# Graph attention in one-tile groups: batches of eight tiles, with new instruction orders on every engine

### What is the reference?

```python
N_NODES, D, EDGES = 6250, 256, 106250        # the nodes' self loops are among the edges

def gnn(features, indices, W_layer, b_layer, w_a1, b_a1, w_a2, b_a2):
    h = features @ W_layer.T + b_layer
    a1 = (h @ w_a1.T + b_a1)[:, 0]
    a2 = (h @ w_a2.T + b_a2)[:, 0]
    row, col = indices[0], indices[1]
    v = leaky_relu(a1[row] + a2[col], negative_slope=0.01)
    m = segment_max(v, row, num_segments=n)
    ev = exp(v - m[row])
    s = segment_sum(ev, row, num_segments=n)
    att = ev / s[row]
    return segment_sum(att[:, None] * h[col], row, num_segments=n)

x = x + gnn(layernorm(x), edge_index, ...)
```

### What does the change do?

Groups become single tiles, and the list of the attention is padded to 880 tiles. Eight tiles form a batch, and a ring holds the rows of five batches in quads of four. The exponential is no longer taken on the grid: the running maximum of eight tiles is one scan, every edge's own offset and shift come from a product of the one-hot tile with two columns, and the edge's weight is put into the one-hot by ScalarE. The table's rows carry a column of ones, so that the product with the rows also sums the weights. A batch's spread, its exponentials and its weighing lie in three successive periods; each engine has an order of its own for the halves of these steps. Matrices of the tile's block and of its nodes' `a1` are prepared when the records are loaded.

```diff
@@ -56,7 +56,7 @@
     return Cut(g, k, steps * un, steps * un * g, steps * un * g + 2, un, steps)
-CUT_A = cut(4, 8)
+CUT_A = cut(1, 40)
 CUT_B = cut(1, 22)
 HB = 64
 MB = HB + NB
@@ -67,8 +67,11 @@
 XP = 544
 XN = EC - XP
 ROW = 264
-LOW = -1.0e30
-FLOOR = 1.0e20
+LOW = -(2.0 ** 100)
+AW = 264
+GT8 = 8
+RING = 5
+BODY = 10
 SLOPE = 0.01
 SC = 16
@@ -520,197 +523,277 @@
...
+def gather_quads(pool, table, rows, records, s_pass, s_rows, s_out):
+    ring = RING * 2
+    for q in range(CUT_A.NT // 4):
+        s = q % ring
+        if q >= ring:
+            pool.wait_ge(s_out, (q - ring + 1) * 4)
+            pool.sem_inc(s_pass, 1)
+        for j in range(4):
+            pool.indirect_dma_start(
+                out=rows[:, s * 4 + j, :], out_offset=None, in_=table,
+                in_offset=bass.IndirectOffsetOnAxis(ap=records[:, q * 4 + j, 0:1], axis=0)).then_inc(s_rows[s], 16)
 def attention(nc, m):
...
+        rows = cx.sb("rows", [P, RING * GT8, ROW])
+        key = cx.sb("key", [P, NT + 2 * GT8], BF16)
+        lanes = cx.sb("lanes", [P, P, GT8], BF16)
+        miss = [cx.sb(f"miss{b}", [P, P, GT8], BF16) for b in range(RING)]
+        low = cx.sb("low", [P, P], BF16)
+        hotT = [cx.sb(f"hotT{b}", [P, 4 * P]) for b in range(2)]
+        hot_w = [cx.sb(f"hot_w{b}", [P, P]) for b in range(4)]
+        cmax = [cx.sb(f"cmax{b}", [P, GT8]) for b in range(2)]
+        top = [cx.sb(f"top{b}", [P, GT8]) for b in range(2)]
+        tn = cx.sb("tn", [P, GT8])
+        dm = [cx.sb(f"dm{b}", [P, GT8]) for b in range(2)]
+        scale = [cx.sb(f"scale{b}", [P, GT8]) for b in range(2)]
+        z = cx.sb("z", [P, GT8])
+        lk = cx.sb("lk", [P, GT8])
+        arg = [cx.sb(f"arg{b}", [P, GT8]) for b in range(2)]
+        weight = [cx.sb(f"weight{b}", [P, GT8]) for b in range(2)]
+        minus = [cx.sb(f"minus{b}", [P, GT8]) for b in range(2)]
+        ps_a = [cx.pb(f"ps_a{b}", [P, 4, P]) for b in range(2)]
+        ps_o = [cx.pb(f"ps_o{b}", [P, D + 1]) for b in range(4)]
+        ps_e = cx.pb("ps_e", [P, GT8, 2])
+        both = m.both
...
+        def earlier(i, n, by):
+            return (i, n - by) if n >= by else (i - 1, n - by + BODY)
...
+            def spread(i, n, h):
+                g = i * BODY + n
+                b, s = n % RING, n % RING * 2 + h
+                wait(pe, s_hotT, g * 2 + (h - 1))
+                pe.wait_ge(s_miss, g + 1)
+                pe.wait_ge(s_rows[s], (i * (BODY // RING) + (n // RING + 1)) * 64)
+                for j in range(4):
+                    k = h * 4 + j
+                    nc.tensor.matmul(ps_a[h][:, j, :], miss[b][:, :, k], low[:], start=True, stop=False)
+                    a2 = rows[:, s * 4 + j, D + 1:D + 2].to_broadcast([P, P])
+                    ins = nc.tensor.matmul(ps_a[h][:, j, :], a2, m.ident[:], start=False, stop=True)
+                ins.then_inc(s_bc, 1)
+            def weigh(i, n, h):
+                s = n % RING * 2 + h
+                for j in range(4):
+                    t = (i * BODY + n) * GT8 + (h * 4 + j)
+                    pe.wait_ge(s_hot_w, t + 1)
+                    wait(pe, s_acc, t - 3)
+                    nc.tensor.matmul(ps_o[j][:], hot_w[j][:], rows[:, s * 4 + j, 0:D + 1], start=True, stop=True)\
+                        .then_inc(s_out, 1)
+            def each(i, n):
+                g = i * BODY + n
+                pe.wait_ge(s_hotT, g * 2 + 2)
+                pe.wait_ge(s_negm, g + 1)
+                wait(pe, s_arg, g)
+                for j in range(GT8):
+                    ins = nc.tensor.matmul(ps_e[:, j, :], hotT[j // 4][:, j % 4 * P:(j % 4 + 1) * P],
+                                           both[:, :, bass.ds(g * GT8 + (j + 1), 1)], start=True, stop=True)
+                ins.then_inc(s_each, 1)
+                for n in range(BODY):
+                    if not (first and n < 1):
+                        each(*earlier(i, n, 1))
+                    for h in range(2):
+                        spread(i, n, h)
+                        if not (first and n < 2):
+                            weigh(*earlier(i, n, 2), h)
+            groups(pe, body)
+            each(*earlier(END, 0, 1))
+            for by in (2, 1):
+                for h in range(2):
+                    weigh(*earlier(END, 0, by), h)
...
+        @block.scalar
+        def _(act):
+            def aim(i, n, h):
+                g = i * BODY + n
+                act.wait_ge(s_minus, g + 1)
+                for j in range(4):
+                    k = h * 4 + j
+                    t = g * GT8 + k
+                    wait(act, s_out, t - 3)
+                    nc.scalar.activation(hot_w[j][:], miss[n % RING][:, :, k], ACT.Identity, scale=minus[n % 2][:, k:k + 1],
+                                         bias=weight[n % 2][:, k:k + 1]).then_inc(s_hot_w, 1)
+            def keep(i, n, h):
+                g = i * BODY + n
+                act.wait_ge(s_max, g * 2 + (h + 1))
+                wait(act, s_each, g)
+                nc.scalar.activation(hotT[h][:], ps_a[h][:].rearrange("p j e -> p (j e)"), ACT.Copy, scale=-1.0 / LOW, bias=1.0)\
+                    .then_inc(s_hotT, 1)
+            def exponents(i, n):
+                g, b = i * BODY + n, n % 2
+                act.wait_ge(s_dm, g + 1)
+                wait(act, s_acc, (g - 1) * GT8)
+                nc.scalar.activation(scale[b][:], dm[b][:], ACT.Exp).then_inc(s_scale, 1)
+                act.wait_ge(s_arg, g + 1)
+                nc.scalar.activation(weight[b][:], arg[b][:], ACT.Exp).then_inc(s_weight, 1)
+                act.wait_ge(s_weight, g + 1)
+                nc.scalar.activation(minus[b][:], weight[b][:], ACT.Copy, scale=-1.0).then_inc(s_minus, 1)
+            def body(i, first):
+                for n in range(BODY):
+                    if not (first and n < 2):
+                        aim(*earlier(i, n, 2), 0)
+                    keep(i, n, 0)
+                    if not (first and n < 1):
+                        exponents(*earlier(i, n, 1))
+                    if not (first and n < 2):
+                        aim(*earlier(i, n, 2), 1)
+                    keep(i, n, 1)
...
+            def mark(i, n):
+                g = i * BODY + n
+                wait(dve, s_hot_w, (g - (RING - 1)) * GT8)
+                keys = key[:, bass.ds(g * GT8, GT8)].unsqueeze(1).to_broadcast([P, P, GT8])
+                v.tensor_tensor(miss[n % RING][:], lanes[:], keys, ALU.not_equal).then_inc(s_miss, 1)
+            def highest(i, n, h):
+                g = i * BODY + n
+                dve.wait_ge(s_bc, g * 2 + (h + 1))
+                v.tensor_reduce(cmax[n % 2][:, h * 4:(h + 1) * 4], ps_a[h][:], AX.X, ALU.max).then_inc(s_max, 1)
+            def shift(i, n):
+                g, b = i * BODY + n, n % 2
+                at = bass.ds(g * GT8, GT8)
+                negm, earlier = both[:, 1, bass.ds(g * GT8 + 1, GT8)], both[:, 1, at]
+                dve.wait_ge(s_max, g * 2 + 2)
+                ch.link(v.tensor_tensor_scan(top[b][:], m.restart[:, at], cmax[b][:], top[1 - b][:, GT8 - 1:GT8], ALU.add, ALU.max))
+                ch.link(v.scalar_tensor_tensor(tn[:], top[b][:], -1.0, both[:, 0, bass.ds(g * GT8 + 1, GT8)], ALU.mult, ALU.add))
+                v.scalar_tensor_tensor(negm, tn[:], SLOPE, tn[:], ALU.mult, ALU.min).then_inc(s_negm, 1)
+                dve.wait_ge(s_negm, g + 1)
+                wait(dve, s_scale, g - 1)
+                ch.link(v.tensor_tensor(dm[b][:], negm, earlier, ALU.subtract))
+                v.tensor_scalar_min(dm[b][:], dm[b][:], 0.0).then_inc(s_dm, 1)
+            def exponent(i, n):
+                g, b = i * BODY + n, n % 2
+                s = n % RING * GT8
+                dve.wait_ge(s_each, g + 1)
+                ch.link(v.tensor_tensor(z[:], rows[:, s:s + GT8, D + 1], ps_e[:, :, 0], ALU.subtract))
+                ch.link(v.scalar_tensor_tensor(lk[:], z[:], SLOPE, z[:], ALU.mult, ALU.max))
+                wait(dve, s_weight, g - 1)
+                ch.link(v.tensor_tensor(arg[b][:], lk[:], ps_e[:, :, 1], ALU.add))
+                ch.link(v.tensor_scalar_min(arg[b][:], arg[b][:], 0.0))
+                dve.sem_inc(s_arg, 1)
+            def add(i, n, h):
+                dve.wait_ge(s_scale, i * BODY + (n + 1))
+                for j in range(4):
+                    k = h * 4 + j
+                    t = (i * BODY + n) * GT8 + k
+                    b = dve.value_load(m.etab_a[0:1, bass.ds(t, 1)], min_val=0, max_val=NB - 1)
+                    dve.wait_ge(s_out, t + 1)
+                    wait(dve, s_acc, t)
+                    acc = m.acc_all[:, bass.ds(b * AW, D + 1)]
+                    v.scalar_tensor_tensor(acc, acc, scale[n % 2][:, k:k + 1], ps_o[j][:], ALU.mult, ALU.add).then_inc(s_acc, 1)
+            for n in range(2):
+                mark(0, n)
+                for n in range(BODY):
+                    highest(i, n, 0)
+                    if not (first and n < 2):
+                        add(*earlier(i, n, 2), 0)
```

(145 more changed lines are left out.)

### What does the profiler show before the change?

One profiled execution on the slowest core, in us unless ns is written; L12 is line 12 of the kernel. 1 busy time (PEld: TensorE's weight loads), 2 busy tenths in 40 slices (PEclk: granted clock), 3 DMA queues, 4 the chain that ended last, 5 costly groups with the idle time before them and its releaser, 6 DMA issues. The chain is left out here.

```text
span 6738.1 us, 108063 instructions
## 1 busy us (share of the span) xinstructions
PE 4895.4 (73%) x22434; PEld 3348.4 (50%) x22435; DVE 3367.3 (50%) x10508; ACT 1501.9 (22%) x3455; POOL 4343.6 (64%) x4476
## 2 busy tenths in 40 slices
PE   5678877777776409999516888887788787833992
PEld 3453266666665409999413333333433333323992
DVE  7687666666665811111025555554555555463115
ACT  0005634444443105555200000000000000001551
POOL 5777477777776567777765777777377777702003
PEclk7759989999998559999756566666765666555996
DMA  4100044444446331111033333334333333442113
GB/s 147 36 1 1 7 104 105 107 106 105 107 106 89 115 112 37 37 37 37 19 107 108 105 105 104 104 105 101 99 105 104 105 105 105 102 128 78 36 36 123
DMA packets 312125, 569.27 MB, mean 84 GB/s; under 512 B 102616, under 2 KB 207410, under 8 KB 310592
## 3 DMA queue, kind: packets, MB, share of 16 engines
q0 software_dynamic: 192496, 409.66, 24.0%
q1 hardware_dynamic: 96048, 136.12, 5.9%
q10 hardware_dynamic: 23328, 21.24, 0.9%
HBM read 469.64 MB, written 97.06 MB: 84 GB/s over the span
## 5 line engine op out<-in xcount | busy, mean ns | idle before, releaser
L518 POOL DMA_INDIRECT all_big<-table,all_big x2784 | 2677.2, 962 | 1043.6 <-issue 846.2
L746 PE MATMUL conv_ps_o<-all_big 128*128 128x256 f32 x3520 | 1802.6, 624 | 444.4 <-DMA all_big<-table,all_big 206.4
L746 PEld LDWEIGHTS conv_ps_o<-all_big 128*128 128x128 f32 x3520 | 808.3, 282 | 1438.1 <-DVE all_big L757 1132.9
L766 DVE TENSOR_TENSOR all_big<-all_big,conv_ps_o 128x256 f32 x1760 | 741.4, 421 | 1095.8 <-PE conv_ps_o L746 992.2
L192 POOL DMA_INDIRECT list_b<-first_place_b x831 | 802.4, 966 | 303.3 <-issue 261.0
L192 POOL DMA_INDIRECT list_a<-all_big x545 | 554.2, 1017 | 216.5 <-issue 171.1
L588 PE MATMUL att_ps_o<-all_big 128*128 128x256 f32 x2048 | 534.2, 408 | 42.6 <-DVE all_denom L642 41.2
L757 DVE TENSOR_SCALAR all_big<-all_lane_row,all_big 128x128 f32<-128x128 f32 x1760 | 526.4, 299 | 14.3 <-issue 14.2
L1188 POOL DMA_INDIRECT all_big<-results,all_out_gather x150 | 161.3, 1076 | 523.6 <-PEq L1885 437.7
L588 PEld LDWEIGHTS att_ps_o<-all_big 128*128 128x128 f32 x2048 | 403.3, 208 | 98.3 <-DVE all_denom L642 45.0
L602 PE MATMUL att_ps_a<-all_ident_h,all_big 128*128 128x128 bf16 x1024 | 232.4, 227 | 264.4 <-DMA all_big<-table,all_big 234.3
(11 more groups left out here) (301 smaller groups left out, 6429.8 us busy)
## 6 DMA issues: line engine op xcount, KB each, us to landing
all_big<-table,all_big POOLq DMA_INDIRECT x2784, 2.7
slots<-pre_zeros SPq DMA_DIRECT2D x1, 13568.0 KB
ea_x<-slots SPq DMA_DIRECT2D x106, 128.0 KB
results<-ea_y ACTq DMA_DIRECT2D x106, 128.0 KB
list_b<-first_place_b POOLq DMA_INDIRECT x831, 3.2
table<-all_big SPq DMA_DIRECT2D x50, 256.0 KB
list_a<-all_big POOLq DMA_INDIRECT x545
all_big<-in_e0w SPq DMA_DIRECT2D x1, 8192.0 KB
```

The lines of the kernel that those rows point to most:

```text
L518: pool.indirect_dma_start(out=rows[s][:, j, :], out_offset=None, in_=table, in_offset=bass.IndirectOffsetOnAxis(ap=records[:, u * G + j, 0 ...
L746: ins = nc.tensor.matmul(ps_o[p][:], onehot[p][:, j, :], rows[s][:, j, :], start=j == 0, stop=j == G - 1)
L766: v.tensor_tensor(acc, acc, ps_o[s % 2][:], ALU.add).then_inc(s_acc, 1)
```

### What were the times without the change?

| what | value |
|---|---|
| median of 3 runs | 6740.27 us (6738.75 to 6744.51) |
| profiled execution | 6739.8 us |
| its span in the trace | 6738.1 us |
| granted TensorE clock, mean of the span | 0.761 |
| TensorE busy | 4895.4 us (73%) |
| VectorE busy | 3367.3 us (50%) |
| ScalarE busy | 1501.9 us (22%) |
| GpSimd busy | 4343.6 us (64%) |
| row fetches of attention and both convolutions (L518) | 2784, 2677.2 us busy |

### What happened to the run time?

The edit cost 7.9% of the run time.

The changed kernel takes 7275.88 us (median of 4 runs, 7262.6 to 7285.31) against 6740.08 us before: ratio 1.0792, 95% interval 1.0774 to 1.0811. It is 536 us slower, where 6,772 us were forecast. The profiled execution has a span of 7272.2 us at a granted TensorE clock of 0.733.

What follows compares the result with a forecast made beforehand. The prediction took the loop through three engines, not the row fetches, to set the pace: 12.2 us per batch, 1,342 us for 110 batches, 24 us more than before, plus about 8 us, hence 6,772 us, between 6,590 and 6,890.

Steps and rivals of the forecast that it cites:

- the ring: Attention, through TensorE, VectorE and ScalarE: steps each batch passes in turn, 12.2 us per batch, 1,342 us for 110 batches.
- product of offsets and shifts: TensorE, next batch's offsets and weights, needing the shift: eight two-pass products at 0.11 us a pass, 1.8 us per batch.
- four adds at 0.48 plus a hand-over, 2.6 us: VectorE, adds of each half of a batch: four at 0.48 us plus a hand-over, 2.6 us, counted twice per batch.
- spread until its maximum starts, 1.5 us: TensorE's spread of a batch, until VectorE's maximum starts: 1.5 us per batch.
- maximum: VectorE, behind the spread and ahead of the first half's adds: 0.7 us per batch.
- exponent: VectorE, behind the first half's adds: entered as four short links, 0.8 us per batch.
- exponential until the first aim: ScalarE, behind VectorE's exponent: two exponential-side steps of 0.2 us with hand-overs, 0.7 us per batch.
- first aim until the weighing: ScalarE's first aimed one-hot, behind the exponentials: 0.3 us per batch.
- weighing until the first add: TensorE's first weighing, ahead of the second half's adds: 0.5 us per batch.
- shift: VectorE, behind the second half's adds and ahead of the next product: three links, 0.7 us per batch.
- About 8 us: Outside the batches: preparing the per-tile offsets and the longer drain add about 8 us together.
- the loop falls under 10.3 us and about 6,563 us: Attention: cheaper hand-overs and two-column products, fetches keep their pace, 144 fetches saved, about 6,563 us; chance of faster 0.41.

### Why was the prediction wrong?

The prediction named the right mechanism, a ring of steps that TensorE, VectorE and ScalarE hand to each other once per batch, and the right side, slower, though with a chance of no more than 0.51. It mis-sized the ring: 12.2 us per batch, 1,342 us for 110 batches, against 17.2 us measured; and so it gave 32 us of loss where there were 536. Three prices were too low: that of an add, and those of the two steps of TensorE that run at its lower clock, the spread (the product that lays the edges' offsets out over a grid) and the product of offsets and shifts.

**The main cause.** A turn of the ring, 17.2 us per batch of eight tiles, is longer than the eight fetches, which need 10.3 at the pace of the kernel before. TensorE's queue takes the product that needs the last shift ahead of the next spread and the older weighing, which need neither. So VectorE, behind its shift, waits for the product and then for the spread before it can take a maximum and add. With that product moved behind the spread and the first weighing, and nothing else changed, the kernel took 6815.2 us and not 7275.9: the batch fell from 17.2 to 13.1 us, while the mean granted clock (0.75 and 0.76) and the pace of the adds stayed. The prediction had this order in its ring; what it had wrong were the prices of the steps.

**The step that failed first: "four adds at 0.48 plus a hand-over, 2.6 us".** The estimate took an add's busy time plus a hand-over, 0.65 us. An add came every 0.99 us, because each loads its block number through VectorE's sequencer (302 ns for the load, about 0.59 us with the register work around it), and that is not part of the instruction's duration. The kernel before has the same load (306 ns) at every add, so its price was there to be read. The two halves took 3.8 us (with 0.45 us until the first add) and 3.4 us, not 2.6 each. With all tiles added to one block and no number loaded, an add came every 0.59 us, and the kernel took 6887.8 us; TensorE's mean clock rose with it, from 0.75 to 0.84, so not all of that gain is the adds'.

**The second: "spread until its maximum starts, 1.5 us".** The estimate was taken from the kernel before, from a spread at a granted clock of 1.00. In the ring TensorE waits for the shift (VectorE's new maximum) and for the aim (ScalarE's weights in the one-hots), up to 3.5 and 3.0 us at a time, and the spread took 2.99 us at a clock of 0.50. The product has the same fault: its 1.8 us hold where the clock was 0.95 (1.93 us), but in the next turn, at 0.50, it took 3.44 us. No run held the clock up; that the clock lengthens these steps rests on the rows, where the same records of the spread took 1.53 us at 1.00 and 2.99 us at 0.50. A forecast that makes an engine wait more must not price its work at the clock of the busier kernel.

**All terms.** The estimates stand against the measured times, in us, of the turn from 1505.68 us on, and against their means over the 40 turns between 1,200 and 1,900 us:

| step | estimate | one turn | mean |
|---|---|---|---|
| product of offsets and shifts | 1.8 | 1.93 | 2.72 |
| spread until its maximum starts | 1.5 | 2.99 | 2.97 |
| maximum | 0.7 | 0.69 | 0.69 |
| first adds | 2.6 | 3.82 | 3.74 |
| exponent | 0.8 | 0.86 | 0.87 |
| exponential until the first aim | 0.7 | 0.35 | 0.36 |
| first aim until the weighing | 0.3 | 0.65 | 0.65 |
| weighing until the first add | 0.5 | 0.85 | 0.94 |
| second adds | 2.6 | 3.37 | 3.43 |
| shift | 0.7 | 0.85 | 0.90 |
| sum | 12.2 | 16.36 | 17.27 |

By the means the two sets of adds make 2.0 of the 5.1 us that were missing, the spread 1.5 and the product 0.9. The 0.3 us for the first aim came from no row: one aim ran 0.60 us, and the weighing began 0.65 us behind its start.

**The drain.** "About 8 us" for the preparation and the drain together: the first fetch came 6.7 us earlier than before, not later, but from the last fetch to the last add 43.2 us more passed: 40 adds, the five batches of a full ring of rows, were still to come, and they went at the slow pace.

**The other side, "the loop falls under 10.3 us and about 6,563 us".** It was wrong for the kernel as changed, and so was its reason, that hand-overs and products of two columns might cost less than allowed: taken together they cost more. But its size holds for a ring that is short enough: with the product moved and no block number loaded, the batch took 10.4 us and the kernel 6554.4 us, 2.7% faster than before. That kernel leaves the sums per block out; what the 880 fetches are worth in a kernel that keeps them was not measured.

### What carries over to other kernels?

When steps of several batches are interleaved on in-order engines, write down for each engine what stands ahead of each step, look for the ring that this closes, and put work that needs nothing new (here the spread and the older weighing) ahead of the work that waits for another engine. Price each step of such a ring by the distance between starts, not by its busy time, and look at the rows of the engine's own queue: a number loaded into a register for an address is paid on every turn. A wait that an order creates can cost a second time: here the spread that came behind TensorE's waits ran at a clock of 0.50 and took twice as long.

### What was not expected of the hardware?

A load of one number into VectorE's registers took 302 ns of its sequencer, and with the register work around it held adds of 484 ns to one every 0.99 us. ScalarE's 128-column ACTIVATE with a scale and a bias per row, on bf16 columns eight elements apart, took 600 ns, against 202 ns for one column and 687 ns for 512 contiguous f32 columns from PSUM before the change; which part of its form costs this wasn't tried. The two gains, 4.1 us per batch with the order changed and 3.5 us without the loads (about a third of that along with a higher clock), made 6.7 us together and not 7.6, as the fetches' pace stopped them.
